# Sum of squares over two halves: added in TensorE's accumulator, one matmul group earlier, instead of on GpSimd

**Trace summary.** How to read it: one execution, slowest core, us unless ns; L and a number is a source line. 1 busy time by engine, 2 the same in 40 slices (tenths; PEclk the granted TensorE clock), 3 DMA queues, 4 the chain that set the end, 5 groups by cost and what they waited for, 6 DMA issues and landing times.

```text
span 2050.6 us, 27033 instructions
## 1 busy us (share of the span) xinstructions
PE 1888.5 (92%) x9062; PEld 905.6 (44%) x9062; DVE 1571.7 (77%) x2465; ACT 1116.5 (54%) x1754; POOL 427.4 (21%) x441
## 2 busy tenths in 40 slices
PE   6551689999999999999999999999999999999996
PEld 4431334444444444444444444444444444444442
DVE  6859888786969697877879696968778796969532
ACT  5674474737465564747374745546473737455431
POOL 3322302121212122121211111222212111212211
PEclk8665799999999999999999999999999999999998
DMA  6421022332333242423324232424242232323233
GB/s 208 159 67 31 31 62 62 92 63 72 74 87 66 69 91 52 100 54 94 69 63 80 82 72 69 85 54 100 51 100 63 70 73 82 72 61 73 62 73 51
DMA packets 74344, 155.84 MB, mean 76 GB/s; under 512 B 8769, under 2 KB 16961, under 8 KB 74306
## 3 DMA queue, kind: packets, MB, share of 16 engines
q0 software_dynamic: 27136, 83.90, 21.4%
q1 hardware_dynamic: 47170, 71.46, 10.2%
HBM read 54.67 MB, written 33.55 MB: 43 GB/s over the span
## 4 chain that ended last, share of the span: by engine, by line
PE 79%; ACT 5%; DVE 2%; issue 2%; POOL 0%; DMA 0%; ACTq 0%; POOLq 0%; DVEq 0%
PE PG L460 20%; PE PU L460 20%; PE Y L470 20%; PE PX L323 9%; PE PX L400 8%; ACT ev L599 3%; PE PX L374 1%; ACT ra L641 1%; PE PX L482 1%; ACT rb L643 1%; DVE rfg L1096 0%; DMA hid<-sqr 0%; ACT sqr L717 0%; POOL hid L1314 0%; DVE q_sum L887 0%
## 5 line engine op out<-in xcount | busy, mean ns | idle before, releaser
L460 PE MATMUL PG<-h,wgu 128*128 128x512 f16 x2048 | 491.7, 380 | 0.4 <-ACT hid L707 0.4
L460 PE MATMUL PU<-h,wgu 128*128 128x512 f16 x2048 | 485.2, 380 | 2.5 <-DVE wgu L960 2.0
L470 PE MATMUL Y<-wpr,hr 128*128 128x512 bf16 x2048 | 486.4, 380 | 0.0
L714 ACT ACTIVATE hr<-hb 128x512 f16<-128x512 f32 x256 | 160.5, 627 | 360.5 <-DVE hb L1150 360.2
L707 ACT ACTIVATE hid<-PG 128x512 f32<-128x512 f32 x256 | 151.7, 592 | 360.1 <-PE PG L460 359.8
L460 PEld LDWEIGHTS PG<-h,wgu 128*128 128x128 bf16 x2048 | 196.8, 98 | 249.9 <-DVE h L1009 23.8
L460 PEld LDWEIGHTS PU<-h,wgu 128*128 128x128 bf16 x2048 | 200.6, 98 | 239.4 <-DVE wgu L960 2.9
L470 PEld LDWEIGHTS Y<-wpr,hr 128*128 128x128 f16 x2048 | 199.8, 99 | 237.9 <-DVE ev L1173 7.4
L1150 DVE TENSOR_TENSOR hb<-PU,hid 128x512 f32<-128x512 f32 x256 | 175.5, 686 | 143.5 <-PE PU L460 140.9
L1305 POOL TENSOR_TENSOR tick<-tick 128x1 f32<-128x1 f32 x128 | 65.6, 512 | 916.8 <-ACT sqr L717 813.6
L1155 DVE TENSOR_TENSOR hr<-hb,hr 128x512 f16<-128x512 f32 x256 | 174.9, 683 | 47.1 <-ACT hr L714 47.1
(11 more groups left out here) (184 smaller groups left out, 2422.9 us busy)
## 6 DMA issues: line engine op xcount, KB each, us to landing
hid<-sqr POOLq DMA_DIRECT2D x128, 512.0 KB, 4.5
z<-in_L_attn_x_dram SPq DMA_DIRECT2D x32, 512.0 KB, 4.1
x1n<-in_L_attn_x_dram SPq DMA_DIRECT2D x32, 512.0 KB, 4.0
out_dram<-x1n SPq DMA_DIRECT2D x32, 512.0 KB, 2.8
sqr<-in_L_ffn_w_gate_up_dram SPq DMA_DIRECT2D x32, 256.0 KB, 3.7
out_dram<-yb POOLq DMA_DIRECT2D x16, 512.0 KB, 5.6
out_dram<-ev POOLq DMA_DIRECT2D x16, 512.0 KB, 7.4
sqr<-in_L_ffn_w_proj_dram SPq DMA_DIRECT2D x16, 256.0 KB, 3.0
```

The costliest lines, as they stand in the source:

```text
L460: last = mm(bank[:, :], wgu[:, k, up * H + hm * P:up * H + (hm + 1) * P], h2[:, p, k, :], start=k == p == 0, stop=k == KD - 1 and p == 1)
L470: last = mm(Y[j][:, :], hr[:, hm % 4, p, j * P:(j + 1) * P], wpr[:, hm, :], start=hm == p == 0, stop=hm == HM - 1 and p == 1)
L714: A(hr[:, hm % 4, 0, :], hb[:, hm % 2, :], ACT.Copy).then_inc(sg["hid_hi"], 1)
```

**Old kernel.**

| | before |
|---|---|
| median of 3 runs | 2051.59 us (2049.39 to 2052.3) |
| profiled execution, its own time | 2052.3 us |
| its span in the profile | 2050.6 us |
| TensorE matmul busy | 1888.5 us (92%), 9062 instructions |
| VectorE busy | 1571.7 us (77%) |
| ScalarE busy | 1116.5 us (54%) |
| GpSimd busy | 427.4 us (21%) |
| share of TensorE in the chain that ended last | 79% |

**Computes.**

```python
gu = jnp.einsum('bsd,hd->bsh', x, wq_gu)
gate, up = jnp.split(gu, 2, axis=-1)
h = jax.nn.silu(gate) * up                      # 2048 wide
inv = jax.lax.rsqrt(jnp.mean(h * h, axis=-1, keepdims=True) + eps)
return jnp.einsum('bsh,dh->bsd', h * inv, wq_p) # ternary weights
...
x = x + gb * ffn
```

**Change tried.** GpSimd no longer adds the two halves of ssum. TensorE contracts each half with the column of ones and accumulates both in PSUM, and it waits for the DMA's semaphore directly. The call of ssq moves from behind the up group of step 1 to ahead of it, behind the gate group.

```diff
--- before.py
+++ after.py
@@ -167,7 +167,7 @@
             "z2_ready", "t2_done", "t2_free", "h2_hi", "h2_lo", "ln1", "ln2",
 
             "gate_done", "silu_done", "up_done", "hid_ready", "hid_hi", "hid_sq", "hid_lo", "sum_done",
-            "proj_done", "ticked", "sum_whole", "ssq_done", "rms", "y_free", "out_added", "x1_stored",
+            "proj_done", "ticked", "ssq_done", "rms", "y_free", "out_added", "x1_stored",
             "ln1_root", "ln2_root", "rms_root")}
 
 
@@ -472,14 +472,16 @@
                     last.then_inc(sg["proj_done"], 1)
 
                 def ssq():
-                    pe.wait_ge(sg["sum_whole"], c)
+                    pe.wait_ge(sg["sum_done"], SUMS * c)
 
                     if i_is(i, CHUNKS):
                         pe.wait_ge(sg["rms"], RMS * (CHUNKS - 2) + 1)
                     else:
                         pe.wait_ge(sg["t2_free"], KD * (i + 1))
                     for j in range(NT):
-                        last = mm(PX[0][:, j:j + 1], ssum[:, 0, j * P:(j + 1) * P], ones[:, :], start=True, stop=True)
+                        for n in range(2):
+                            last = mm(PX[0][:, j:j + 1], ssum[:, n, j * P:(j + 1) * P], ones[:, :],
+                                      start=n == 0, stop=n == 1)
                     last.then_inc(sg["ssq_done"], 1)
 
                 def spread_peaks():
@@ -504,6 +506,8 @@
                         t2(1)
                     if f:
                         gate_up(hm, 0)
+                    if prev and hm == 1:
+                        ssq()
                     if a1 and hm == 12:
                         t1(0)
                         t1(1)
@@ -520,8 +524,6 @@
                         spread_peaks()
                     if f:
                         gate_up(hm, 1)
-                    if prev and hm == 1:
-                        ssq()
                     if a2 and hm == 11:
                         w_out(0)
                         w_out(1)
@@ -1309,10 +1311,6 @@
                     else:
                         G.dma_start(ssum, pair).then_inc(sg["sum_done"], 16)
 
-                def add_halves():
-                    pool.wait_ge(sg["sum_done"], SUMS * c)
-                    G.tensor_tensor(ssum[:, 0, :], ssum[:, 0, :], ssum[:, 1, :], ALU.add).then_inc(sg["sum_whole"], 1)
-
                 def residual(j):
                     if j == 0:
                         pool.wait_ge(sg["x_again"], 16 * B * (a + 1))
@@ -1338,7 +1336,6 @@
                     if h is not None:
                         prep(h)
                     if prev and hm == 1:
-                        add_halves()
                         root("rms", 2, c - 1, RMS * (c - 1) + 1)
                         for bb in range(B):
                             finish(bb)
```

**Estimate beforehand.** The prediction took TensorE's chain of matmul groups as the bound. Its terms, 14 x 0.70 + 0 + 0.2, gave about +10 us: 2061.5 us, between 2056 and 2068, with a chance of 0.83 for slower.

**Outcome.** Run time went up by 0.65%.

| | before | after |
|---|---|---|
| median | 2051.64 us | 2063.65 us (2062.93 to 2068.22, 4 runs) |
| ratio | | 1.0065, 95% interval 1.0051 to 1.0079 |
| profiled execution, its own time | 2052.3 us | 2066.16 us |
| its span | 2050.6 us | 2064.5 us |
| TensorE busy, instructions | 1888.5 us, 9062 | 1907.9 us, 9190 |

What follows compares the result with a forecast made beforehand.

Steps and rivals of the forecast that it cites:

- the pace setter: Where the change acts: TensorE, with the chain of waits running through one matmul group after another, 1.73 us each.
- the additional matmul time: Square-sum matmuls on saturated TensorE: doubled from 8 to 16 instructions, 1.58 us, 0.79 us more per chunk.
- The net per ordinary chunk: TensorE in an ordinary chunk: 0.79 us more matmul time less 0.09 us of waiting, net 0.70 us.
- the 14 chunks that it counted: Of 16 square-sum groups, those outside the late-sums and last chunks: 14 x 0.70 us.
- the Y banks: First projection group: its banks came free late, 1.82 us instead of 1.73 us; that 0.09 us of waiting goes.
- the removal of the addition: GpSimd, chunk shown: the 1.36 us addition was ready before TensorE came at 1179.49, so removing it frees nothing.
- VectorE was busy: VectorE took up the up projection only at 1180.82, being busy; with its end at 1181.1, VectorE slips 0.3 us.
- no new wait for the sums: Square sums one group earlier: TensorE comes at 1177.77, the sums landed 0.5 us before, so no new wait.
- the slower side: Sums landing later than in the chunk shown stop TensorE with the up projection behind it, some 5 us over the run.
- the chunk where sums land late: The other chunk where TensorE waited for the addition, 1.2 us: saving roughly cancels cost, 0 in the sum.
- The last chunk: Last chunk, outside the loop: minus the 1.25 us addition, plus 1.5 us for eight instructions, about +0.2 us.
- The way to the other side: Second half far cheaper, absorbed by projections; the 1.25 to 1.36 us addition goes where sums land late: about 2048 us; faster 0.07.

**Why the prediction was right in its direction, its range and its main mechanism, and which steps it had wrong.**

Main cause. The change makes TensorE contract both halves of the squared sums in fp32, sixteen instructions per chunk instead of eight, on an engine with no idle time between its groups, and what it takes away held TensorE up only in one chunk with late sums, in the last chunk and by 0.09 us in an ordinary one. Three kernels make a ladder from before to after. With the addition taken off GpSimd and only one half contracted at the old place, so that the result lacks the other half: 2046.24 us, 5.4 us less than the 2051.66 us of the kernel before. With both halves contracted at that same place: 2063.3 us, 17.1 us more. With the square sums also one group earlier: 2063.65 us, 0.35 us more, and the ranges overlap (2061.61 to 2063.78 and 2062.93 to 2068.22). So the doubled contraction is the loss, the removed addition gives a third of it back, and the new place is nearly neutral. At the new place the second half alone is worth 16.5 us (2063.65 less 2047.12), so the price hardly depends on the place, and with one half contracted the new place costs 0.9 us (2047.12 against 2046.24).

Point by point:

- The prediction took TensorE as the pace setter and let the additional matmul time fall whole into the chunk. It does: in the chain of waits the square-sum group went from 0.79 to 1.68 us between groups that follow without a gap.
- It sized the addition by scaling eight instructions' 0.79 us to sixteen, 0.79 us more. Measured is 0.89 us, so each additional instruction takes 0.11 us and the first eight take 0.10 us each. The net per ordinary chunk was forecast as 0.70 us and is 0.80 us (112.16 to 112.96 us between two such groups). Over the 14 chunks that it counted, that is 1.4 us. Its sum, about 10 us, fell 2 us short of the measured 12.0 us.
- It took back 0.09 us because VectorE would free the Y banks in time. Right: the projection group behind them took 1.73 us instead of 1.82 us, and VectorE's lead on it grew by 0.48 us, as forecast (0.79 less 0.3). Both slips were 0.1 us longer than forecast: counted from the gate group ahead, TensorE came to the projection 0.89 us later and VectorE to the up projection 0.41 us later.
- It said that the removal of the addition frees nothing in an ordinary chunk. On TensorE's path that is right but for those 0.09 us. It overlooked what the addition did to VectorE: the row read as "VectorE was busy" was busy because its 128x1024 clamp took 1.58 us beside the addition, and takes 0.69 us without it.
- It expected no new wait for the sums, which land 0.5 us ahead of TensorE. Thirteen of the fifteen chunks inside the run bear that out. In two TensorE stopped, for 0.6 us in the one with late sums and for under 0.1 us in another, whose square-sum group then took 1.95 us. The stops of some 5 us over the run that it named as the slower side did not come.
- It let cost and saving cancel in the chunk where sums land late. This step is wrong. Compared over the two distances that contain it, the chunk went from 225.65 us (113.32 and 112.33) to 228.47 us (113.57 and 114.90), 2.8 us where two ordinary distances give 1.6 us, so this chunk itself cost 2.0 us where the forecast put 0. The saved wait of 1.16 us was partly replaced by one of 0.61 us, the longer group cost its 0.89 us, and behind it TensorE fell to its lower clock level (granted clock 0.57 over 4 us) and lost 1.7 us in two groups (2.50 and 2.66 us instead of 1.75 and 1.73). In the kernel before, the wait stood behind the up projection and no lower clock followed it. Nor did one follow with the doubled contraction at the old place, where TensorE did not stop, or with half of it at the new place, where it stopped for 0.63 us. Each of these is one profiled execution; whether the lower clock comes in every execution of the changed kernel is not shown.
- The last chunk was forecast at about +0.2 us: an addition of 1.25 us goes, eight more instructions of 1.5 us come. Measured: 1.31 us go with the step to it, 1.38 us come, +0.1 us.
- The way to the other side that it named, a second half far cheaper than the first, is excluded: the second half costs slightly more than the first. The 2048 us named for that case is close to what the kernels with one half measure, 2047.12 and 2046.24 us.

The two profiled executions differ by 13.9 us in span, 1.9 us more than the medians. Of these, 12.8 us lie in the 14 distances from the first square-sum group to the fifteenth: 12 ordinary chunks at 0.80 us, 2.0 us in the late one and 1.2 us in the one with the short stop. Another 0.4 us lie behind that, and 0.7 us ahead of the first group, in the set-up. The 0.7 us belong neither to the additional instructions nor to the new place: among the six profiled kernels the time at which TensorE is done with the gate group of step 1 in the first such chunk varies by over 2 us, with the same code ahead of it. The steps sized too low, 1.4 and 2.0 us, were read from this pair, which stands further apart than the medians; how the 2 us that the forecast missed by the medians divide between them is not shown.

What stays open: of the 5.4 us of the removal the traces assign 2.6 us to the 14 distances (1.5 us to the late chunk, the rest to the banks' wait) and 1.3 us to the last addition and the step to it. The two profiled executions differ by more, 8.3 us in span: 2.3 us lie ahead of the first square-sum group and 2.1 us behind the start of the last, where TensorE's clock fell at another moment. No run isolates these. The doubling's 17.1 us is likewise more than 15 times 0.89 us plus 1.4 us, 14.8 us. In that profiled pair the part from the start of the last square-sum group on is 3.3 us longer: the group took 3.40 us against 1.05 us, since in one the lower clock had set in by then (0.59 from 2039 to 2043) and in the other not (0.97 from 2025 to 2027). Why it came sooner in one is not shown.

**What to carry to other kernels.**

Work moved from an idle engine to the one without idle time costs its full price there, however tidy the accumulation looks: price the added instructions by the chain row of the same instructions, and treat what is removed as worth only the wait that it ended last. Before moving a consumer earlier in a saturated queue, compare when its input lands with when the engine comes: half a microsecond of margin held in 13 of 15 chunks. With the addition kept and the square sums moved ahead, the input came 0.97 us after the engine and cost 1.23 us per chunk, since the group also ran 0.26 us longer after the stop, and that kernel took 2072.16 us. When an instruction on one engine takes twice its other occurrences' time, look at what its neighbour runs at that moment.

**What the runs showed of the hardware that was not expected.**

A GpSimd addition and a VectorE clamp (the step that limits to a minimum and a maximum) that were issued to overlap did not both run at their own pace: by their ends, one waited for the other. In the kernel before, the addition ran from 1177.25 to 1178.61, and the clamp, issued at 1177.58, ended at 1179.16, 0.55 us after the addition, which is most of its undisturbed time of 0.69 us:

```profile
1177.58 1.58 DVE L1041 TENSOR_SCALAR rfg<-ph 128x1024 f32<-128x1024 f32 x1
```

In the late chunk of the kernel before the order is the reverse:

```profile
1402.50 1.22 DVE L1053 SCALAR_TENSOR_TENSOR ra<-ra,rd 128x1024 f32<-128x1024 f32 x1
1402.67 2.17 POOL L1314 TENSOR_TENSOR hid<-hid 128x512 f32<-128x512 f32 x1 [3.73 <-DMA hid<-sqr]
1403.64 1.75 DVE L1155 TENSOR_TENSOR hr<-hb,hr 128x512 f16<-128x512 f32 x1
```

A VectorE instruction with two inputs was running when the addition came at 1402.67; the addition took 2.17 us instead of 1.36 us, and the next VectorE instruction with two inputs took 1.75 us instead of 0.68 us. The Trainium skill, page "SBUF — State Buffer", section "SBUF: two separate sides", says of the port pair that GpSimd and VectorE share: "The shared pair is an exclusive lock, not a bandwidth split". These rows agree with it in the main: the later of the two ended most of its own time after the earlier, the clamp 0.55 us of 0.69 us, the addition 1.12 us of 1.36 us, the step behind it 0.55 us of 0.68 us.

Idle time of TensorE was no sure sign of a lower clock. With the place alone changed it stopped for 0.97 us in each ordinary chunk and stayed at the full level, 2.4 GHz; the late chunk of the kernel before stopped it for 1.16 us, and that of the kernel with half the contraction at the new place for 0.63 us, both also without a fall. In the changed kernel a stop of 0.61 us, and the 16 square-sum matmuls that took 1.94 us behind it, were followed by the lower level, 1.2 GHz, from about 1413 on. A stop of 2.89 us with the place alone changed was followed by it too. In these cases without a fall the square sums behind the stop took 1.05 us; where they took 1.95 us behind a stop of under 0.1 us, in another chunk of the changed kernel, there was none either. What decides between them these runs do not show.
